# A vision tower on one core: one loop for two attentions and the feed-forward, 12 packed tap products instead of 16

### What is the reference?

```
# 64 images of 3 x 84 x 84; tokens of 192 channels, 25 positions + 1 class token per image
h = leaky(bn(conv4x4_stride4(x)))                 # 96 channels, 21 x 21
off = conv4x4_stride4(h)                          # 16 taps x (y, x) at 5 x 5 positions
h = leaky(bn(deform_conv(h, off)))                # bilinear samples at 16 taps, then 96*16 -> 192
h = concat([cls, tokens])                         # (64, 26, 192)
h = h + attn0(layernorm(h))                       # 12 heads of 16; q and k normalized per head
h = h + ffn0(layernorm(h))                        # 4-bit: round(clip(x/a)) @ W1 -> gelu -> round(clip) @ W2
h = h + attn1(layernorm(h))                       # 12 heads, relative position scores
h = h + moe(layernorm(h))                         # 8 experts of 768, the best one for each token
```

### What was edited?

The samples are laid out as 12 slots of 128 rows: three taps of each four stand in rows 0 to 95, and the fourth tap is cut into three blocks of 32 rows that fill rows 96 to 127. ScalarE copies the even images out of PSUM, VectorE the odd ones, four copies an image. The shift of the second normalization is added by VectorE, which also takes the leaky step alone. GpSimd runs one power operation after its last position broadcast. One unrolled loop of 26 rounds takes the place of the three loops; in round i the engines work on attention 0 of tile i (and i+1 to i+4), feed-forward of tiles i-1 and i-2, and attention 1 of tile i-6 (and i-5 to i-2). The banks of PSUM are shared among them, with waits for one another. The feed-forward goes by single tiles. The second expert weight (w2) is loaded after the second attention.

```diff
-                for k in range(TAPS):
-                    n = C1 + 1 if k == 0 else C1
-                    m = mm(dcn_ps, view(samp[:n, k, 0, 0:1], [[1, TT]]), wdcn[:n, k, :], start=(k == 0), stop=(k == TAPS - 1))
+                for k in range(SLOTS):
+                    m = mm(dcn_ps, view(samp[:, k, 0, 0:1], [[1, TT]]), wdcn[:, k, :], start=(k == 0), stop=(k == SLOTS - 1))
...
             def sampled(t, b):                       # VectorE, odd b; ScalarE has the same for even b
                 dve.wait_ge(samp_ready, IPT * t + b + 1)
-                v.tensor_copy(samp[:C1, :, b, 1:TOK],
-                              view(samp_ps[b % 2][:C1, 0:1], [[POS, TAPS], [1, POS]])).then_inc(samp_evac, 1)
+                v.tensor_copy(view(samp[:C1, 0, b, 1:2], [[3 * TT, TAPS // 4], [TT, 3], [1, POS]]),
+                              view(samp_ps[b % 2][:C1, 0:1], [[4 * POS, TAPS // 4], [POS, 3], [1, POS]]))
+                for i in range(3):
+                    m = v.tensor_copy(view(samp[C1:, i, b, 1:2], [[3 * TT, TAPS // 4], [1, POS]]),
+                                      view(samp_ps[b % 2][32 * i:32 * i + 32, 3 * POS:3 * POS + 1], [[4 * POS, TAPS // 4], [1, POS]]))
+                m.then_inc(odd_evac, 1)
...
             def tokens(t):
+                dve.wait_ge(dcn_ready, t + 1)
+                v.tensor_tensor(dleak[:], dcn_ps, shift2[:], ALU.add).then_inc(dleak_ready, 1)
                 dve.wait_ge(dleak_ready, t + 1)
-                v.tensor_tensor(dmax[:], dcn_ps, dleak[:], ALU.max).then_inc(dmax_ready, 1)
+                v.scalar_tensor_tensor(dmax[:], dleak[:], SLOPE, dleak[:], ALU.mult, ALU.max).then_inc(dmax_ready, 1)
...
+            g.tensor_tensor(warm[:], eps[:], eps[:], ALU.add).then_inc(S["warmed"], 1)
+            g.tensor_tensor(warm[:], warm[:], mhalf[:], ALU.pow).then_inc(S["warmed"], 1)
...
+            for i in range(-LEAD, NT + LAG):         # VectorE; LEAD, LAG = 4, 6
+                a, q, p, b = i, i - 1, i - 2, i - 6
+                if has(a + 4) and a + 4 > 0:
+                    ln(0, a + 4)
+                if has(q):
+                    quant_first(q)
+                if has(b + 1):
+                    shifted(b + 1)
+                if has(a):
+                    divide(a)
+                if has(a + 4):
+                    norm(0, a + 4)
+                if has(b + 1):
+                    probabilities(b + 1)
+                if has(a + 3):
+                    head_norm(a + 3)
+                if has(p):
+                    scale_out(p)
+                if has(a):
+                    residual(0, a)
+                    stats(a)
+                if has(b + 2):
+                    keys(b + 2)
+                if has(q):
+                    clip(q)
+                if has(b + 4):
+                    ln(1, b + 4)
+                if has(b + 3):
+                    spread_queries(b + 3)
+                if has(b + 4):
+                    norm(1, b + 4)
+                if has(b):
+                    residual(1, b)
+                    router_stats(b)
...
+            # TensorE, the same rounds, in this order: turn_tokens0(a+3), weighted0(a) and scores0(a+1),
+            # turn_qk0(a+2), turn_tokens1(b+3), turn_quant(q), queries_keys0(a+3), hidden(q), values0(a+2),
+            # project_hidden(p), project0(a), turn_qk1(b+2), turn_probs(b), scores1(b+2),
+            # queries_keys1(b+3), weighted1(b), values1(b+2), project1(b)
+            def turn_probs(t, k):
+                if k == 0:
+                    after(pe, "px_ready", t + 1)
+                    after(pe, "hattn0", t + 7)
+                    after(pe, "qx_ready0", t + 10)
+                    after(pe, "exp_ready", t + 8)
...
+            # ScalarE, the same rounds: tokens_out0, quant_last, exp0, tokens_out1, quant_out, exp1, qk_out0,
+            # squares, gelu (6 pieces of 104 columns), values_out0, queries_out, probs_out x3, scores_out,
+            # hidden_quant, keys_out, heads_out, values_out1
```

More of the change, by code:

```diff
@@ L21 @@
 TAPS = KP * KP
+SLOTS = TAPS - TAPS // 4
 OG = 4
@@ L309, in has, with after @@
         def has(t):
[L311 to L326, removed]
+            return 0 <= t < NT
+        def after(eng, done, n):
+            if n > 0:
+                eng.wait_ge(S[done], min(n, NT))
+        LEAD, LAG = 4, 6
         block = ctx.enter_context(nc.Block())
@@ L512, in _ @@
+            pool.wait_ge(S["hattn1"], NT)
+            for u in range(2):
+                g.memset(xgT[u][KC:KC + 1, :, :], 1.0).then_inc(S["ms_small"], 1)
             for k in range(4):
@@ L703, in weighted0 @@
+            def weighted0(t, c):
+                if c == 0:
+                    after(pe, "exp_ready", t + 1)
+                    after(pe, "v_evac0", t + 2)
+                    after(pe, "o_evac", t)
+                    after(pe, "ke_ready", t - 4)
                 for e in range(2):
@@ L743, in _, with scores0 @@
-            pe.wait_ge(S["cw"], 3)
-            pe.wait_ge(S["blk_const"], 1)
-            pipelined(pe, tile0)
-            pe.wait_ge(S["quant_round"], 4)
-            pe.wait_ge(S["quant_dve"], 9)
+            def scores0(t, c):
+                if c == 0:
+                    after(pe, "qT_evac0", t + 1)
+                    after(pe, "exp_ready", t)
+                    after(pe, "qx_ready0", t + 2)
+                    after(pe, "gel_ready", t - 2)
+                    after(pe, "f2_scaled", t - 3)
+                    after(pe, "ke_ready", t - 5)
+                    after(pe, "se_ready", t - 5)
+                    after(pe, "v_evac1", t - 5)
+                for j in range(4):
+                    rows = slice(32 * j, 32 * j + 32)
+                    m = mm(bank[4 + j][:TT, c * TT:(c + 1) * TT], qT[0][t % 2][rows, 3 + c, :], qT[0][t % 2][rows, c, :], start=True, stop=True)
+                if c == 2:
+                    m.then_inc(S["s_ready0"], 1)
@@ new lines, in turn_qk0 @@
+            def turn_qk0(t):
+                after(pe, "qx_ready0", t + 1)
+                after(pe, "xT_evac0", t + 2)
+                after(pe, "hattn0", t - 2)
+                after(pe, "qT_evac1", t - 6)
+                after(pe, "hattn1", t - 8)
+                for c in range(2 * H // 4):
+                    dst = bank[0][:, c * TT:(c + 1) * TT] if c < 4 else bank[2][:, (c - 4) * TT:(c - 3) * TT]
+                    m = tr(dst, view(qkp[t % 2][:, 4 * c, :], [[1, 128]]), ident[:TT, :TT])
+                m.then_inc(S["qT_tr0"], 1)
@@ L827, in weighted1, with queries_keys0, hidden @@
-            def weighted1(t, u):
+            def queries_keys0(t):
+                after(pe, "xT_evac0", t + 1)
+                after(pe, "exp_ready", t - 1)
+                after(pe, "qx_ready0", t)
+                for c in range(2):
+                    m = mm(qk_ps[0], xT[0][t % 2][0:KC + c, c, :], wqkv[0][0:KC + c, c, 0:2 * D], start=(c == 0), stop=(c == 1))
+                m.then_inc(S["qk_ready0"], 1)
+            def hidden(t):
+                after(pe, "xqT_evac", t + 1)
+                after(pe, "exp_ready", t + 3)
+                after(pe, "gel_ready", t)
+                after(pe, "se_ready", t - 3)
+                for k in range(FM):
+                    for j in range(2):
+                        m = mm(bank[5 + k // 3][:, (k % 3) * TT:(k % 3 + 1) * TT], wq1[:, j, 128 * k:128 * k + 128], xqT[t % 2][:, j, :],
+                               start=(j == 0), stop=(j == 1))
+                m.then_inc(S["fh_ready"], 1)
@@ new lines, in values0, with project_hidden @@
+            def values0(t):
+                after(pe, "o_evac", t - 1)
+                after(pe, "v_evac0", t)
+                after(pe, "ke_ready", t - 6)
+                for c in range(2):
+                    m = mm(v_ps[0], xT[0][t % 2][0:KC + c, c, :], wqkv[0][0:KC + c, c, 2 * D:3 * D], start=(c == 0), stop=(c == 1))
+                m.then_inc(S["v_ready0"], 1)
+            def project_hidden(t):
+                after(pe, "hq_ready", t + 1)
+                after(pe, "f2_scaled", t)
+                after(pe, "exp_ready", t + 4)
+                after(pe, "ke_ready", t - 2)
+                after(pe, "v_evac1", t - 2)
+                for k in range(FM):
+                    m = mm(f2_ps, hq[t % 2][:, k, :], wq2[:, k, :], start=(k == 0), stop=(k == FM - 1))
+                m.then_inc(S["f2_ready"], 1)
@@ new lines, in scores1 @@
+            def scores1(t):
+                after(pe, "qT_evac1", t + 1)
+                after(pe, "ke_ready", t + 1)
+                after(pe, "gel_ready", t + 4)
+                after(pe, "exp_ready", t + 6)
+                after(pe, "se_ready", t)
+                for c in range(H // 2):
+                    for r in range(2):
+                        m = mm(bank[5 + r][:TT, c * W:(c + 1) * W], qT[1][t % 2][64 * r:64 * r + 64, c, :],
+                               ke[t % 2][64 * r:64 * r + 64, c, :], start=True, stop=True)
+                m.then_inc(S["s_ready1"], 1)
```

(227 more changed lines are left out.)

854 lines of the change are left out of this document (295 added, 559 removed).

### What did one profiled run look like?

One profiled execution on the slowest core, in us unless ns is written; L12 is line 12 of the kernel. 1 busy time (PEld: TensorE's weight loads), 2 busy tenths in 40 slices (PEclk: granted clock), 3 DMA queues, 4 the chain that ended last, 5 costly groups with the idle time before them and its releaser, 6 DMA issues.

```text
span 976.2 us, 17192 instructions
## 1 busy us (share of the span) xinstructions
PE 803.5 (82%) x6260; PEld 583.2 (60%) x6261; DVE 664.7 (68%) x1453; ACT 406.0 (42%) x710; POOL 209.9 (21%) x239
## 2 busy tenths in 40 slices
PE   4599999999999998569988436688989956099997
PEld 3366656666666665347766223467766736089996
DVE  6799999998889887148887687357687754123322
ACT  2555545575655543024444355234444522022221
POOL 1332222222222220111010354311222110601111
PEclk9999999999999999859999566659798965589999
DMA  9000300140000000003233100022222210311220
GB/s 223 18 18 17 77 15 22 29 170 27 18 18 18 2 1 0 18 0 90 63 91 98 49 0 1 17 46 46 48 58 58 48 22 0 106 51 46 61 58 1
DMA packets 38039, 42.66 MB, mean 44 GB/s; under 512 B 27431, under 2 KB 31108, under 8 KB 37808
## 3 DMA queue, kind: packets, MB, share of 16 engines
q1 hardware_dynamic: 35713, 37.83, 15.3%
q0 software_dynamic: 1984, 3.85, 1.3%
q10 hardware_dynamic: 288, 0.25, 0.1%
HBM read 31.71 MB, written 14.64 MB: 47 GB/s over the span
## 4 chain that ended last, share of the span: by engine, by line
PE 64%; DVE 20%; issue 6%; POOL 3%; ACT 3%; DMA 2%; SPq 0%; DVEq 0%; POOLq 0%; ACTq 0%
PE psum L581 16%; PE psum L592 8%; PE psum L912 6%; PE psum L663 6%; PE psum L923 4%; PE psum L557 4%; PE psum L546 3%; PE psum L812 3%; DVE wmapT L1254 2%; POOL slots_in L523 2%; PE psum L669 2%; PE psum L566 1%; PE psum L679 1%; PE psum L721 1%; DVE wmapT L1245 1%
## 5 line engine op out<-in xcount | busy, mean ns | idle before, releaser
L581 PE MATMUL psum<-wmapT,hpix 126*96 126x400 f32 x512 | 191.2, 514 | 1.1 <-DVE samp L1258 1.1
L1254 DVE TENSOR_TENSOR wmapT<-wmapT,tentx 126x800 f32<-126x800 f32 (+1 forms) x128 | 147.6, 1153 | 6.1
L581 PEld LDWEIGHTS psum<-wmapT,hpix 126*96 126x96 f32 x512 | 79.4, 164 | 72.9 <-issue 68.5
L974 ACT ACTIVATE wmapT<-pall,pixneg 126x800 f32<-126x800 f32 (+1 forms) x128 | 118.6, 954 | 2.1 <-POOL pall L430 2.1
L430 POOL PARTITION_BROADCAST pall<-wdcn x16 | 48.9, 3057 | 279.7 <-issue 242.7
L592 PE MATMUL psum<-wdcn,samp 96*104 96x192 f32 (+1 forms) x512 | 87.2, 328 | 3.5 <-DVE samp L1258 3.5
L592 PEld LDWEIGHTS psum<-wdcn,samp 96*104 96x104 f32 (+1 forms) x512 | 82.2, 170 | 6.8 <-DVE samp L1258 5.4
L1245 DVE TENSOR_SCALAR wmapT<-wmapT 126x800 f32<-126x800 f32 (+1 forms) x128 | 82.0, 641 | 2.8 <-ACT wmapT L974 2.8
L1174 ACT ACTIVATE hT<-psum 128x768 f32<-128x768 f32 x20 | 16.2, 812 | 113.5 <-PE psum L912 113.5
L663 PE MATMUL psum<-wqkv,xT 97*104 97x384 f32 (+1 forms) x128 | 60.1, 600 | 0.9 <-ACT xT L1037 0.9
L944 ACT ACTIVATE leak<-psum 126x384 f32<-126x384 f32 x64 | 27.9, 487 | 75.8 <-PE psum L546 75.8
(11 more groups left out here) (220 smaller groups left out, 1490.2 us busy)
## 6 DMA issues: line engine op xcount, KB each, us to landing
w<-in_e_w SPq DMA_DIRECT2D x16, 576.0 KB
xcol<-in_xcol SPq DMA_DIRECT2D x32, 189.0 KB, 3.5
rel_scratch<-se SPq DMA_DIRECT2D x16, 375.4 KB
slots_in<-in_empty SPq DMA_DIRECT2D x1, 3860.0 KB
xg<-slots_in SPq DMA_DIRECT2D x20, 193.0 KB, 2.4
rel<-rel_scratch SPq DMA_DIRECT2D x64, 31.7 KB
wdcn<-in_dcn_w SPq DMA_DIRECT2D x1, 1152.0 KB
raw<-in_f_w SPq DMA_DIRECT2D x2, 576.0 KB, 11.2
```

The costliest lines, as they stand in the source:

```text
L581: m = mm(samp_ps[b % 2][:C1, 0:TAPS * POS], hpix[t % 3][:, b, k, :], wmapT[t % 2][:, k, b, :, :], start=(k == 0), stop=(k == NK - 1))
L974: nc.scalar.activation(wmapT[t % 2][:n, k, b, :, :], pall[t % 2][:n, 0, b, :, :], ACT.Abs, bias=pixneg[:n, 1 + k:2 + k]).then_inc(absy_rea ...
L1254: v.tensor_tensor(w, w, tentx[:n, b, :, :], ALU.mult).then_inc(map_ready, 1)
```

### What were the times without the change?

| | us |
|---|---|
| median of 3 runs | 972.79 |
| profiled execution, its own time | 977.98 |
| span of its trace | 976.2 |
| TensorE busy | 803.5 (82%) |
| VectorE busy | 664.7 (68%) |
| ScalarE busy | 406.0 (42%) |
| GpSimd busy | 209.9 (21%) |

### What happened to the run time?

Run time went up by 5.2%.

| | before | after |
|---|---|---|
| median, us | 970.71 (4 runs) | 1023.32 (4 runs, 1021.0 to 1025.3) |
| ratio, 95% interval | | 1.0523 (1.0452 to 1.0595) |
| span of the trace, us | 976.2 | 1023.5 |
| TensorE busy, mean granted clock | 82%, 0.88 | 83%, 0.82 |
| VectorE busy | 68% | 65% |

What follows compares the result with a forecast made beforehand. TensorE was taken to set the token stage's pace, and a chain of VectorE then TensorE steps the merged rounds. The sum was 972.8 - 13 - 8 - 5 = 946 us, 8 times in 10 between 900 and 985.

Steps and rivals of the forecast that it cites:

- Token stage, 13 us forecast: Token stage: packing 16 products into 12 saves TensorE 21.8 us, of which 13 count because VectorE is nearly level.
- Early power operation, 8 us forecast: Between the stages: GpSimd's 8.05 us wait ahead of the first normalization root leaves the path, 8 us.
- The merged loop, 376 us forecast against 381: Two attentions and feed-forward: overlap could give 100 us back, but little is expected; 376 us, 5 less.
- Both terms of the sum: Merged loop: some ten full rounds of 21 us or more, plus about 160 us for sixteen partial ones.
- Full rounds at 21 us, ten of them: Merged loop: VectorE's list to the keys, about 13 us, TensorE's tail, about 6, then 1 us, plus latencies.
- Sixteen partial rounds at 160 us: Both ends of the merged loop: sixteen partial rounds take about 160 us.
- Two ScalarE table changes a round stay off the path: Merged loop: ScalarE's two table changes a round stay off the path of the round; no time was added.
- The strongest way to slower, 995 us: TensorE's gaps keep the clock near 0.63, tail grows 4 us a round, token stage gives nothing; slower overall 0.15.

### Why the forecast of a gain was wrong

The kernel was forecast to go from 972.8 to 946 us and went to 1023.3 us (ratio 1.0523, 1.0452 to 1.0595). The main cause: the merged loop costs 66.4 us (1023.3 against 956.9 us with the three loops kept and the token stage and the power operation changed). A tile in it costs 22.9 us, where the three loops do a tile in 20.6 us, and its first and last rounds cost more than the starts and ends of the three loops. In the trace a full round is a ring of VectorE, TensorE and DRAM steps that wait for one another (21.4 us), longer than VectorE's own list in it (17.3 us).

- **Token stage, 13 us forecast: the mechanism was right, the size a little large.** Packing 16 tap products into 12 takes a tile from 22.5 to 21.6 us in the trace, and the last tap product's result is read at 394.7 instead of 404.1 us, 9.4 us earlier: 0.9 us a tile in the steady part, nearly nothing in the first three tiles.
- **Early power operation, 8 us forecast: about right.** The idle 8.05 us ahead of the first root left the path and stands as 6.91 us inside the token stage; from the end of the token stage to the first transposition it is 6.2 us instead of 13.4. The Trainium skill's "GPSIMD Engine Reference", section 2.1, says that the first call to a freshly loaded GpSimd kernel also pays a load of about 6 us that no instruction in the profile shows. The trace agrees in kind, with 8.05 and 6.91 us in which it shows no instruction; that they are such a load is not shown. With these two parts alone the kernel took 956.9 us, 13.4 us less, where 21 were forecast and the traces show 9.4 + 7.2 = 16.6 us up to the first transposition; where the rest went is open.
- **The merged loop, 376 us forecast against 381: this step failed.** It took 449 us. Both terms of the sum were mis-sized, and a round of the forecast length had nothing to win in the first place. (The sum itself is a little off: ten rounds of 21 us and 160 us are 370, and 376 takes 21.6 us a round.)
  - *Full rounds at 21 us, ten of them:* there are eleven in 249 us, with a mean spacing of 22.7 us. The forecast followed VectorE's list to the keys and then TensorE's tail, and in outline that is the ring of the trace, 21.4 us. It left out the relative scores' way through DRAM (7.6 us from the score product's end to the sum), which stands near the start of that list; most of it overlaps other work, and VectorE stood still for it 12.8 us in the eleven rounds. With the sum moved out of its way the rounds were 21.3 us. It also gave the clock no part in this term: in two of the ten spacings, 27.1 and 26.3 us, TensorE was busy nearly throughout at a granted clock of 0.51 and 0.55; the other eight have a mean of 21.7 us.
  - *Sixteen partial rounds at 160 us:* there are fifteen, in 101 + 99 = 200 us. At the end only the second attention is left, and its rounds still take 15 to 22 us, where its own loop took 8.8 to 9.2 us a tile. That loop made the keys ahead of the wait for the relative scores; the merged round makes them behind it. With VectorE's softmax moved behind the keys the last five spacings fell from 91.0 to 72.8 us, and the kernel took 1002.3 us.
  - *No gain in the full rounds:* 381 us over 16 tiles is 23.8 us, but that holds the loops' starts and ends. The steady steps were 6.8 us (first attention), 4.0 us (feed-forward) and 8.8 to 9.2 us (second attention), 20 us together. A round of 21 us is longer than that, so the ends alone would have had to win. Cutting four of the 16 tiles out of the loops shows it in time: 91.6 us less in the merged loop, 82.6 us less in the three loops. So about 36 of the 66 us are longer rounds, and about 30 are longer ends; the split is rough, as 1 us in these times is 4 us in it.
- **Two ScalarE table changes a round stay off the path: nearly right.** With a function in Gelu's place that needs no change of table the kernel took 1016.0 us, 7.3 less, for 32 loads of 1.28 us in the trace, so most of their 41 us was hidden. The Trainium skill's "ScalarE: Activation LUTs", section "What ACT_TABLE_LOAD costs", puts a switch at about 2.66 us with its drain, 85 us for 32 by that page's figure, an estimate. The trace agrees with the load alone: in 26 of the 32 switches the instruction behind the load starts 1.31 us after the end of the one ahead of it, and the measurement decides.
- **The strongest way to slower, 995 us, named the right side and a lesser part of the mechanism:** a low granted clock from TensorE's gaps (its own terms, 40 us and the token stage's 13 on top of 946, give 999). The clock was 0.68 over the merged loop (0.80 over the three loops). But with the gaps filled by repeated transpositions the clock of the full rounds rose from 0.74 to 0.89, that of the whole loop to 0.81, and the kernel still took 1016.8 us, 6.5 less. What shortened the round was less VectorE work: without the three refining steps of the head normalization (31 us of small VectorE instructions in all) the kernel took 978.1 us, 45.2 less, in rounds of 19.4 us at a clock of 0.88.

Moving steps alone did not do it: with the softmax, the head normalization and the quantization all taken off the middle of VectorE's list the kernel took 1008.3 us in rounds of 21.4 us, and the waits moved to other steps. Whether a ring of certain steps or simply the sum of VectorE's and TensorE's work sets the round is therefore not settled: both have it fall with VectorE's work. Nor was it tried what the sharing of the PSUM banks among the stages costs by itself. What an order that gives every hand-over a whole round of slack would bring was not tried.

### What carries over to other kernels?

Before merging loops that are pipelined already, compare the merged round with the sum of their steady steps, not with their total time over their tiles. Walk the merged round as a ring: follow one engine's list until it waits for another in the same round, go on there, through DRAM too, until you are back where you began; that length was near the round here (21.4 us, for a mean of 22.7), and the busiest engine's list was not (17.3 us). Then price the partial rounds, in which an order made for the full round runs with only one of the stages.

### What did the runs show of the hardware?

TensorE's granted clock stayed at 0.50, its lower level of 1.2 GHz, for 23 us in a row in which its records show no gap, and full speed (2.4 GHz) came back afterwards. Two stretches of the merged kernel: length, busy us of TensorE, its weight loads, VectorE, ScalarE and GpSimd, then the granted clock, the DMA share and GB/s:

```profile
616.00:639.00 23.00, 23.00 (x175) 17.26 (x174) 13.06 (x39) 11.30 (x24) 3.84 (x6) 0.50 0.11 24
640.00:650.00 10.00, 9.75 (x146) 7.67 (x148) 7.03 (x24) 4.94 (x10) 4.26 (x8) 1.00 0.44 106
```

The same score product (24 instructions) took 2.30 us at the lower clock and 1.28 us at the higher, in neighbouring rounds of one loop. With 31 us of VectorE work taken out of the merged loop, TensorE's waits in the full rounds got shorter, its clock there rose from 0.74 to 0.88, and 45 us came back.
